# W_out stage: the products with z's high part for all four batches first, then those with its low part

## The chip, the cores and the metric

The kernel runs on one core of a Trainium2 chip. The metric is the device time of one execution in microseconds (us), the median of the runs shown. TensorE's clock has two levels, 1.2 and 2.4 GHz; the profile gives the granted clock as a share of the higher one.

## The reference, cut to what matters

Two layers are added to x, each as a residual. The first is a gated state-space block: after a convolution, a layer norm and a scan over time, its last line is the product that this case is about.

```python
y = ys.transpose(1, 0, 2) + D * xn
return y * jax.nn.silu(gate) @ W_out.T        # y, gate: (64, 128, 1024); W_out: (512, 1024)
...
x = x + _L0_cond_ref(x, cond_2048, ...)       # the scan layer, ends in W_out
x = x + _L1_cond_ref(x, ..., cond_2048, 16)   # attention with 16 heads
```

## The kernel before, in words

The kernel has stages in a fixed order, with a barrier between them: coefficients, front (W_in, convolution, norm), projections, scan (which writes y and the gate to HBM), merge (this case), attention. Each engine has its own instruction queue, written out by hand, and semaphores order the engines among each other. An engine takes its instructions strictly in order: one that waits holds up all behind it.

`merge` computes x2 = x + (y * gate) W_out for 64 batches of 128 rows. It works in 16 quads of four batches (index q; q = 2 to 14 are in a loop, the others are unrolled) and, inside a quad, in 8 chunks of 128 channels (index c). For each chunk:

- TensorE's `turn` transposes y of the four batches into one of two banks `side` (four small matmuls, line 1063). It is issued two chunks ahead of the products.
- VectorE's `gated` multiplies by the gate and writes z (line 1107).
- ScalarE's `split` writes `z_high`, z rounded to the fast format (line 1141).
- VectorE's `rest` writes `z_low` = z - z_high (line 1111). Its semaphore is `z_split`; that of z_high is `z_high_ready`.
- TensorE's `products` multiplies (lines 1078 to 1080). A full-precision product is made of three fast ones: z_high w_high, z_low w_high and z_high w_low. They are added in PSUM, in a bank `sums[b]` of each batch b, over the 8 chunks of the quad. So a chunk has 12 products. z is the stationary operand, of which 128x128 are loaded before each product, and W_out the moving one, 512 columns wide.

At c = 7 the last product of batch b raises `sum_ready`. VectorE's `add_x` waits for it, adds x and writes x2 (line 1118), which raises `x2_done`. The bank `sums[b]` is then free, and the first product of batch b in the next quad waits for that. VectorE's order around the change of a quad is fixed: gated of chunk 1, add_x of batch 0, rest of chunk 1, add_x of batches 1, 2 and 3, gated of chunk 2. In the first quad it also makes w_low, a chunk at a time. Meanwhile GpSimd splits the five attention weights (lines 1049 and 1052), once, near the stage's start. ScalarE's queue stores x2.

Of the kernel before, what the change touches and what calls it, by code (L numbers as in the profile page):

```python
# [22 lines left out]
NB, S, D, DI, NS = 64, 128, 512, 1024, 16  # L23
NP = 3 * NS
NQ = NB // 4
KC, DC = D // P, DI // P
# [47 lines left out]
def reached(engine, semaphore, value):  # L74

    if not (isinstance(value, int) and value <= 0):
        engine.wait_ge(semaphore, value)
# [891 lines left out]
def merge(nc, d, k):  # L969
# [3 lines left out]
    with ExitStack() as ctx:  # L973
        m = Memory(nc, ctx, "me_")
        w_high = m.sb("w_high", [P, DC, D], F32R)
        w_raw, w_low = m.twice("w_raw", "w_low", [P, DC, D])
# [3 lines left out]
        z_high, z_low = (m.sb(n, [P, 4, 4 * S], F32R) for n in ("z_high", "z_low"))  # L980
# [3 lines left out]
        sums = [m.ps(f"sums{b}", [P, D]) for b in range(4)]  # L984
        names = """wout_loaded wout_high wout_low weights_loaded weight_high weight_low yT_ready z_ready z_split sum_ready x2_done
            rows_ready rows_copied rows_out scale_kept""".split()
        s = {n: m.sem(n) for n in names}
        y_loaded, x_loaded, x2_out = ([m.sem(f"{n}{i}") for i in range(2)] for n in ("y_loaded", "x_loaded", "x2_out"))
        z_high_ready = m.sem("z_high_ready")
# [4 lines left out]
        def quads(engine, step):  # L994

            step(0)
            step(1)
            with engine.Fori(2, NQ - 1) as q:
                step(q)
            step(NQ - 1)  # L1000

        def is_last(q):
            return isinstance(q, int) and q == NQ - 1
# [50 lines left out]
        @block.tensor  # L1054
        def _(pe):
            def turn(q, c):

                n = DC * q + c
                if c % 4 == 0:
                    pe.wait_ge(y_loaded[c // 4], 16 * q + 16)  # L1060
                reached(pe, s["z_ready"], n - 1)
                for b in range(4):
                    mm = pe.transpose(side[c % 2][:, b], y[:, c // 4, b, c % 4 * P:(c % 4 + 1) * P], k["ident"][:])
                mm.then_inc(s["yT_ready"], 1)

            def products(q, c):

                first = isinstance(q, int) and q == 0
                pe.wait_ge(s["z_split"], DC * q + c + 1)
                if first:  # L1070
                    pe.wait_ge(s["wout_low"], c + 1)
                for b in range(4):
                    if c == 0:
                        reached(pe, s["x2_done"], 4 * q - 4 + b + 1)
                        if first and b < 3:
                            pe.wait_ge(s["rows_copied"], 1)
                    cols = slice(b * S, (b + 1) * S)
                    pe.matmul(sums[b][:], z_high[:, c % 4, cols], w_high[:, c], start=c == 0, stop=False)  # L1078
                    pe.matmul(sums[b][:], z_low[:, c % 4, cols], w_high[:, c], start=False, stop=False)  # L1079
                    mm = pe.matmul(sums[b][:], z_high[:, c % 4, cols], w_low[:, c], start=False, stop=c == DC - 1)  # L1080
                    if c == DC - 1:
                        mm.then_inc(s["sum_ready"], 1)

            for kind in range(3):
                for c in range(KC):
                    mm = pe.transpose(sums[kind][0:NB, c * P:(c + 1) * P], k["scales"][:, kind + 1, c], k["ident"][:])
            mm.then_inc(s["rows_ready"], 1)
            turn(0, 0)
            turn(0, 1)

            def step(q):
                for c in range(DC):
                    if c < DC - 2:
                        turn(q, c + 2)
                    elif not is_last(q):
                        turn(q + 1, c + 2 - DC)
                    products(q, c)
            quads(pe, step)
# [776 lines left out]
```

## Time and profile before

| | |
|---|---|
| time, median of 3 runs | 3791.94 us (3787.96 to 3793.8) |
| the profiled execution | 3789.0 us |
| its span | 3787.4 us |
| mean granted TensorE clock | 0.971 |
| TensorE busy (matmul) | 3527.4 us, 93% |
| VectorE / ScalarE / GpSimd busy | 76% / 38% / 43% |
| first to last product of the merge stage (line 1078) | 2053.6 to 2477.3 us |

Times inside the trace are microseconds from the start of the span. PE is TensorE's matmul, PEld its load of the stationary operand (it lies beside the matmul before), DVE is VectorE, ACT ScalarE, POOL GpSimd. A matmul's duration in the rows is its time through the pipeline; how fast they follow each other is read from their starts. In square brackets at a row's end stand the idle time of the engine before it and what ended that.

### The profile page before, as it was taken

The page shows a single profiled execution, that of the slowest core. Times are in us where ns is not written, and L with a number is a line of the kernel's source. Part 1 is how long each engine was busy: PE and PEld are TensorE (multiplying, and loading weights), DVE is VectorE, ACT ScalarE, POOL GpSimd, SP SyncE. Part 2 cuts the span into 40 slices and gives each one's busy share as a digit, 9 for nine tenths or more (in the row PEclk, how much of TensorE's full clock was granted, in tenths as well). Part 3 has the DMA queues.
Part 4 walks back from the last instruction along what each step waited for, and adds up shares of the span by engine and source line. Part 5 has one row for each costly group of instructions (what it writes and reads, how often), then busy time and mean ns, then how long its engine had stood idle before and what let it go on. Part 6 is the DMA issues. An engine that isn't in the chain of part 4 may idle for free. (4 is left out here: it accounts for less than half of the span.)

```text
span 3787.4 us, 63995 instructions
## 1 busy us (share of the span) xinstructions
PE 3527.4 (93%) x21992; PEld 2199.5 (58%) x21992; DVE 2867.5 (76%) x3425; ACT 1434.5 (38%) x3671; POOL 1620.9 (43%) x1323
## 2 busy tenths in 40 slices
PE   6999994599999999999998999979999999999997
PEld 5767763333333333333334788867777777777776
DVE  6898886699999999999997655546555565555654
ACT  3887875111111111111111112235555555555554
POOL 0888887266566666666663300012222222221221
PEclk9999996699999999999998999989999999999999
DMA  2454545578888888888886676633233232232321
GB/s 97 174 187 169 182 172 219 110 183 191 187 187 201 187 187 190 186 187 202 185 189 244 210 255 249 239 107 103 84 89 102 88 103 81 90 102 88 101 67 55
DMA packets 296204, 589.85 MB, mean 156 GB/s; under 512 B 62208, under 2 KB 111984, under 8 KB 278128
## 3 DMA queue, kind: packets, MB, share of 16 engines
q1 hardware_dynamic: 243312, 487.05, 47.1%
q10 hardware_dynamic: 47616, 83.91, 7.3%
q0 software_dynamic: 5120, 16.78, 1.1%
q8 instruction: 101, 1.65, 0.2%
q14 instruction: 55, 0.45, 0.0%
HBM read 399.88 MB, written 187.70 MB: 155 GB/s over the span
## 5 line engine op out<-in xcount | busy, mean ns | idle before, releaser
L923 DVE CUSTOM_DVE_ANT_0 sc_state<-sc_state,sc_bx_ps,sc_kc 128x1024 f32<-128x1024 f32 x1016 | 1285.1, 1340 | 8.6 <-PE sc_bx_ps L852 7.3
L880 PE MATMUL sc_y_ps<-sc_state,sc_c_cols 128*32 128x512 f32 x4088 | 545.5, 606 | 1.8 <-POOL sc_c_cols L822 1.8
L852 PEld LDWEIGHTS sc_bx_ps<-sc_x_rows,sc_b_rows 48*128 48x128 bf16 x2048 | 98.1, 92 | 649.3 <-DVE sc_state L923 386.7
L852 PE MATMUL sc_bx_ps<-sc_x_rows,sc_b_rows 48*128 48x512 bf16 x2048 | 400.3, 388 | 35.2 <-POOL sc_b_rows L814 32.1
L955 ACT ACTIVATE sc_gate<-sc_gate_ps 128x512 f32<-128x512 f32 x128 | 76.7, 599 | 935.7 <-issue 855.7
L1555 ACT ACTIVATE at_probs<-at_scores,at_less 128x128 f32<-128x128 f32 x1024 | 363.5, 402 | 83.1 <-DVE at_less L1666 83.1
L319 DVE SCALAR_TENSOR_TENSOR fr_conv<-fr_xr_ps,conv_w,fr_conv 128x508 f32<-128x508 f32 (+2 forms) x384 | 283.7, 742 | 56.8 <-ACT fr_conv L375 46.9
L1299 POOL TENSOR_TENSOR scales<-scales,at_x 128x512 f32<-128x512 f32 x64 | 81.2, 1269 | 501.5 <-DVE scales L1686 501.5
L814 POOL TENSOR_TENSOR sc_b_rows<-sc_b_rows,sc_mask 112x1024 bf16<-112x1024 bf16 x128 | 271.0, 2139 | 54.2 <-DMA sc_b_rows<-bparts 54.1
L1290 POOL TENSOR_TENSOR at_norm<-at_var,powers 128x1 f32<-128x1 f32 x64 | 41.5, 648 | 552.1 <-DVE at_var L1638 551.8
L1555 ACT ACTIVATION_READ_ACCUMULATOR at_probs<-at_scores,at_less 128x1 f32 x1024 | 247.7, 242 | 0.0
L822 POOL TENSOR_TENSOR sc_c_cols<-head_mask,sc_kc 128x128 f32<-128x128 f32 x256 | 94.2, 399 | 333.0 <-DMA sc_kc<-chunks 332.7
L806 POOL TENSOR_TENSOR sc_y<-sc_y_raw,sc_dx 128x512 f32<-128x512 f32 x128 | 164.1, 1282 | 149.1 <-ACT sc_y_raw L934 107.7
L1078 PE MATMUL me_sums<-me_w_high,me_z_high 128*128 128x512 f32 x512 | 212.9, 416 | 13.7 <-DVE me_z_low L1111 8.8
L1306 POOL TENSOR_TENSOR at_result<-at_result,scales 128x512 f32<-128x512 f32 x64 | 87.7, 1370 | 290.3 <-DVE at_result L1691 290.3
L1141 ACT ACTIVATE me_z_high<-me_z 128x512 fp32r<-128x512 f32 x128 | 81.3, 636 | 334.3 <-DVE me_z L1107 334.3
L1080 PE MATMUL me_sums<-me_w_low,me_z_high 128*128 128x512 f32 x512 | 202.2, 395 | 0.0
L1079 PE MATMUL me_sums<-me_w_high,me_z_low 128*128 128x512 f32 x512 | 202.0, 395 | 0.0
L866 PE MATMUL sc_gate_ps<-sc_x_high,wg_high 128*128 128x512 f32 x512 | 188.7, 450 | 0.2 <-ACT sc_x_high L962 0.2
L462 POOL TENSOR_TENSOR fr_parts<-fr_rest,fr_parts 128x1024 bf16<-128x1024 f32 x64 | 151.9, 2374 | 80.0 <-ACT fr_parts L413 80.0
L1664 DVE TENSOR_REDUCE at_largest<-at_scores 128x16 f32<-128x2048 f32 x64 | 146.1, 2283 | 46.0 <-PE at_scores L1408 45.9
L1676 DVE TENSOR_TENSOR at_probs<-at_probs,at_recip 128x1024 f32<-128x1024 f32 x128 | 175.0, 1367 | 4.4
(270 smaller groups left out, 7510.1 us busy)
## 6 DMA issues: line engine op xcount, KB each, us to landing
sc_x_rows<-xparts SPq DMA_DIRECT2D x384, 256.0 KB, 7.5
xparts<-fr_parts SPq DMA_DIRECT2D x384, 128.0 KB, 1.7
xn<-fr_xn SPq DMA_DIRECT2D x64, 512.0 KB, 2.6
sc_dx<-xn SPq DMA_DIRECT2D x256, 128.0 KB, 9.0
gate<-sc_gate ACTq DMA_DIRECT2D x128, 256.0 KB, 6.2
y<-sc_y ACTq DMA_DIRECT2D x256, 128.0 KB, 4.4
me_y<-y SPq DMA_DIRECT2D x32, 1024.0 KB, 9.3
me_gate<-gate SPq DMA_DIRECT2D x64, 512.0 KB, 7.1
```

What stands on the lines that cost most here:

```text
L319: op = nc.vector.scalar_tensor_tensor(out=conv[:, c % 2, :, i:], in0=xr_ps[c % 3][:, :, 0:S - i], scalar=k["conv_w"][:, c, 3 - i:4 - i], i ...
L806: nc.gpsimd.tensor_tensor(y[:, u], y_raw[:, u], dx[:, par, u], ALU.add).then_inc(y_added, 1)
L814: op = nc.gpsimd.tensor_tensor(b_rows[:, par, g], b_rows[:, par, g], over(mask[:].unsqueeze(1), [ROWS, TB, P]), ALU.mult)
L852: mm = pe.matmul(bx_ps[g][:, dh * 512:(dh + 1) * 512], b_rows[rows, par, g, t], x_rows[rows, par, g, t * 512:(t + 1) * 512], start=True, s ...
L866: mm = pe.matmul(gate_ps[c % 2][:], w[:, part % KC, c * P:(c + 1) * P], x[:, half, part % KC], start=part == 0, stop=part == 11)
L880: mm = pe.matmul(y_ps[t // 4][rows, :], c_cols[:, at_par, g, t], state[:, t % 2, g, dh * 512:(dh + 1) * 512], start=t % 4 == 0, stop=t % 4 ...
L923: op = nc.vector._custom_dve(bass.dve_ops.TENSOR_ADD_SAT, out=state[:, t % 2, g], in0=over(zero[:], [P, DI]) if n % NTB == 0 and t == 0 el ...
L1078: pe.matmul(sums[b][:], z_high[:, c % 4, cols], w_high[:, c], start=c == 0, stop=False)
L1079: pe.matmul(sums[b][:], z_low[:, c % 4, cols], w_high[:, c], start=False, stop=False)
L1080: mm = pe.matmul(sums[b][:], z_high[:, c % 4, cols], w_low[:, c], start=False, stop=c == DC - 1)
L1555: op = nc.scalar.activation(probs[:, b % 2, j, i * S:(i + 1) * S], scores[:, j, i], ACT.Exp, bias=less[:, i, j:j + 1], accum_out=total[:, ...
L1676: nc.vector.tensor_tensor(part, part, over(recip[:, b % 2, heads].unsqueeze(3), [P, 2, 4, S]), ALU.mult).then_inc(s["p_done"], 1)
```

## The change

The same 12 products of a chunk are made, in another order, and the wait is split. Before: for each batch the three products, behind one wait for z_low. Now: behind a wait for z_high, for each batch the two products with z_high; then a wait for z_low, and the product with z_low for each batch. The last product of each batch, which raises `sum_ready` at c = 7, is now the one with z_low. No other engine's code is changed.

```diff
             def products(q, c):
 
                 first = isinstance(q, int) and q == 0
-                pe.wait_ge(s["z_split"], DC * q + c + 1)
+                pe.wait_ge(z_high_ready, DC * q + c + 1)
                 if first:
                     pe.wait_ge(s["wout_low"], c + 1)
                 for b in range(4):
@@ -1076,8 +1076,10 @@
                             pe.wait_ge(s["rows_copied"], 1)
                     cols = slice(b * S, (b + 1) * S)
                     pe.matmul(sums[b][:], z_high[:, c % 4, cols], w_high[:, c], start=c == 0, stop=False)
-                    pe.matmul(sums[b][:], z_low[:, c % 4, cols], w_high[:, c], start=False, stop=False)
-                    mm = pe.matmul(sums[b][:], z_high[:, c % 4, cols], w_low[:, c], start=False, stop=c == DC - 1)
+                    pe.matmul(sums[b][:], z_high[:, c % 4, cols], w_low[:, c], start=False, stop=False)
+                pe.wait_ge(s["z_split"], DC * q + c + 1)
+                for b in range(4):
+                    mm = pe.matmul(sums[b][:], z_low[:, c % 4, b * S:(b + 1) * S], w_high[:, c], start=False, stop=c == DC - 1)
                     if c == DC - 1:
                         mm.then_inc(s["sum_ready"], 1)
```

TensorE, one chunk inside a quad (four transposes, then the 12 products), before:

```order
L1063 MATMUL me_side<-ident,me_y 128x128 x4
L1078 MATMUL me_sums<-me_w_high,me_z_high 128x512
L1079 MATMUL me_sums<-me_w_high,me_z_low 128x512
L1080 MATMUL me_sums<-me_w_low,me_z_high 128x512
L1078 MATMUL me_sums<-me_w_high,me_z_high 128x512
L1079 MATMUL me_sums<-me_w_high,me_z_low 128x512
L1080 MATMUL me_sums<-me_w_low,me_z_high 128x512
```

and the first six are followed by the same three for each of the two batches left. The same chunk with the change:

```order
L1063 MATMUL me_side<-ident,me_y 128x128 x4
L1078 MATMUL me_sums<-me_w_high,me_z_high 128x512
L1079 MATMUL me_sums<-me_w_low,me_z_high 128x512
L1078 MATMUL me_sums<-me_w_high,me_z_high 128x512
L1079 MATMUL me_sums<-me_w_low,me_z_high 128x512
L1078 MATMUL me_sums<-me_w_high,me_z_high 128x512
L1079 MATMUL me_sums<-me_w_low,me_z_high 128x512
L1078 MATMUL me_sums<-me_w_high,me_z_high 128x512
L1079 MATMUL me_sums<-me_w_low,me_z_high 128x512
L1082 MATMUL me_sums<-me_w_high,me_z_low 128x512 x4
```

The last product of batch 0 was the third of the chunk and is now the ninth; that of batch 3 is the twelfth in both. Batch 1's first product was the fourth and is now the third, batch 3's was the tenth and is now the seventh.

VectorE at the change of a quad inside the loop, before (the change leaves it as it is; only line numbers grow by two). ISA and REGISTER_ALU are the sequencer's own work for a wait whose value is in a register:

```order
L1107 TENSOR_TENSOR me_z<-me_side,me_gate 128x512
L1115 ISA
L1116 ISA
L1118 TENSOR_TENSOR me_x<-me_sums,me_x_in 128x512
L1111 TENSOR_TENSOR me_z_low<-me_z,me_z_high 128x512
L1115 REGISTER_ALU
L1118 TENSOR_TENSOR me_x<-me_sums,me_x_in 128x512
L1115 REGISTER_ALU
L1118 TENSOR_TENSOR me_x<-me_sums,me_x_in 128x512
```

Nothing moved here: the add of batch 0 still stands ahead of z_low of chunk 1 and of the other three adds.

## Rows read from the trace of the kernel before

**Rows 1.** Windows: PE, PEld, DVE, ACT, POOL busy (count), PEclk, DMA share, GB/s.

```profile
2100.00:2105.00 5.00, 3.79 (x17) 2.97 (x18) 4.30 (x4) 0.64 (x1) 4.92 (x3) 1.00 0.46 162
2120.00:2122.00 2.00, 2.00 (x5) 1.16 (x6) 2.00 (x4) 0.00 (x0) 0.00 (x0) 0.52 0.00 0
2130.00:2480.00 350.00, 348.12 (x1741) 288.39 (x1739) 181.21 (x271) 68.03 (x107) 0.00 (x0) 1.00 0.67 236
```

**Rows 2.** Waits of TensorE from 2040 to 2490: total us, times, longest.

```profile
PE me_sums L1078 <- DVE me_z_low L1111: 8.8, 5, 5.1
PE me_side L1063 <- DMA me_y<-y: 5.8, 2, 3.5
PE me_sums L1078 <- DVE me_x L1118: 4.9, 2, 2.7
```

**Rows 3.** Timeline of TensorE at a quad's change: start us, us, instruction.

```profile
2169.51 0.48 PE L1078 MATMUL me_sums<-me_w_high,me_z_high 128*128 128x512 f32 x1
...
2170.06 0.40 PE L1080 MATMUL me_sums<-me_w_low,me_z_high 128*128 128x512 f32 x1
...
2171.44 0.39 PE L1080 MATMUL me_sums<-me_w_low,me_z_high 128*128 128x512 f32 x1
...
2172.35 0.60 PE L1063 MATMUL me_side<-ident,me_y 128*128 128x128 f32 x4
2172.70 0.48 PE L1078 MATMUL me_sums<-me_w_high,me_z_high 128*128 128x512 f32 x1
...
2173.49 0.39 PE L1078 MATMUL me_sums<-me_w_high,me_z_high 128*128 128x512 f32 x1
...
2174.18 0.39 PE L1078 MATMUL me_sums<-me_w_high,me_z_high 128*128 128x512 f32 x1
...
2174.63 0.39 PE L1080 MATMUL me_sums<-me_w_low,me_z_high 128*128 128x512 f32 x1
2174.86 0.39 PE L1078 MATMUL me_sums<-me_w_high,me_z_high 128*128 128x512 f32 x1
```

**Rows 4.** Timeline of VectorE at the same quad's change.

```profile
2169.79 0.69 DVE L1107 TENSOR_TENSOR me_z<-me_side,me_gate 128x512 f32<-128x512 f32 x1 [1.11 <-PE me_side L1063]
2170.66 0.69 DVE L1118 TENSOR_TENSOR me_x<-me_sums,me_x_in 128x512 f32<-128x512 f32 x1 [0.18 <-PE me_sums L1080]
2171.27 0.68 DVE L1111 TENSOR_TENSOR me_z_low<-me_z,me_z_high 128x512 fp32r<-128x512 f32 x1
2171.86 1.88 DVE L1118 TENSOR_TENSOR me_x<-me_sums,me_x_in 128x512 f32<-128x512 f32 x3
```

**Rows 5.** Timeline of TensorE in the first three quads.

```profile
2053.60 0.79 PE L1078 MATMUL me_sums<-me_w_high,me_z_high 128*128 128x512 f32 x1 [5.08 <-DVE me_z_low L1111]
...
2077.26 0.66 PE L1063 MATMUL me_side<-ident,me_y 128*128 128x128 f32 x4 [2.35 <-DMA me_y<-y]
...
2087.24 0.50 PE L1078 MATMUL me_sums<-me_w_high,me_z_high 128*128 128x512 f32 x1 [2.21 <-DVE me_x L1118]
...
2100.67 0.50 PE L1078 MATMUL me_sums<-me_w_high,me_z_high 128*128 128x512 f32 x1 [1.09 <-DVE me_z_low L1111]
2101.00 0.39 PE L1079 MATMUL me_sums<-me_w_high,me_z_low 128*128 128x512 f32 x1
...
2119.85 0.62 PE L1078 MATMUL me_sums<-me_w_high,me_z_high 128*128 128x512 f32 x1 [2.69 <-DVE me_x L1118]
...
2121.25 0.79 PE L1078 MATMUL me_sums<-me_w_high,me_z_high 128*128 128x512 f32 x1
```

**Rows 6.** Timeline of VectorE around the change to quad 2.

```profile
2114.91 3.69 DVE L1111 TENSOR_TENSOR me_z_low<-me_z,me_z_high 128x512 fp32r<-128x512 f32 x1 [0.70 <-ACT me_z_high L1141]
...
2119.12 0.68 DVE L1118 TENSOR_TENSOR me_x<-me_sums,me_x_in 128x512 f32<-128x512 f32 x1
...
2120.51 1.88 DVE L1118 TENSOR_TENSOR me_x<-me_sums,me_x_in 128x512 f32<-128x512 f32 x3
```

**Rows 7.** Timeline of the stage's end, VectorE.

```profile
2476.12 2.73 DVE L1118 TENSOR_TENSOR me_x<-me_sums,me_x_in 128x512 f32<-128x512 f32 x4 [4.00 <-PE me_sums L1080]
```

## The prediction

> **What bounds the kernel now.** I read the windows of the merge stage first. From 2130 to 2480 TensorE is busy for 348.12 of 350 us, at full clock, while VectorE is busy for about half of them [rows 1]. So whatever delays TensorE there is paid in full, and nothing is to be gained but by making TensorE's own work shorter. The change leaves that work alone: 12 products a chunk before and after.
>
> Then the waits. In the whole stage TensorE waits 8.8 us for z_low (5 times), 4.9 us for add_x (2 times) and 5.8 us for y from memory (2 times) [rows 2]. All of these lie before 2122: from 2130 on there is none. So the wait that the change shortens exists only in the first two quads, and the other 13 changes of a quad run without a stall, by a slack that I have to measure.
>
> **The slack at the change of a quad.** The timelines of TensorE and VectorE at one change, the one at 2172; all 12 inside the loop (into quads 3 to 14) look like it, and that into quad 15 differs only by some 0.15 us in the first add. Before the change [rows 3, 4]:
>
> - The third product of chunk 7 (2170.06) completes batch 0, and its add starts at 2170.66, 0.60 later: 0.40 for the product, the rest hand-over and the sequencer's work for register waits.
> - z_low follows 0.61 later, then three adds of 0.69 that start 0.60 apart (three in 1.88): ends at 2172.55, 2173.14 and 2173.74.
> - TensorE has its four transposes at 2172.35 and wants the banks of batches 0 to 3 at 2172.70, 2173.49, 2174.18 and 2174.86. The adds are done at 2171.35 and the three times above. Slack: 1.35, 0.94, 1.04, 1.12 us.
>
> With the change two things eat that slack. The sum of batch 0 is complete with the ninth product instead of the third: 2171.44 instead of 2170.06, 1.38 us later, and VectorE's whole chain is tied to it, since the add of batch 0 stands first in its queue. And TensorE comes to batches 1, 2 and 3 one, two and three products earlier, that is 0.23, 0.46 and 0.69 us (0.23 a product: from first to ninth 1.93 us, of which the first takes 0.32, seven spacings). The need is 1.38, 1.61, 1.84 and 2.07 against a slack of 1.35, 0.94, 1.04, 1.12. It is negative for all four.
>
> **One change of a quad, step by step.** The chain on VectorE shifts by 1.38: adds end at 2172.73, 2173.93, 2174.52, 2175.12. From the end of an add to TensorE's start are 0.05 us (2119.12 + 0.68 against 2119.85) [rows 5, 6]. A product behind a real wait is followed by the next only after 0.33 (2100.67 to 2101.00) [rows 5], since its load isn't hidden. So: batch 0 at 2172.78, its second product 2173.11; batch 1 would come at 2173.34 but waits until 2173.98, second 2174.31; batch 2 would come at 2174.54, waits until 2174.57, second 2174.90; batch 3 would come at 2175.13, waits until 2175.17, second 2175.50; the first z_low product (the ninth) at 2175.73. Before, the ninth started at 2174.63 [rows 3]. Loss: **1.10 us**. The z_low wait itself is long fulfilled (z_low of chunk 0 is made a chunk ahead). VectorE's later z of chunk 2 (about 1.4 us later) isn't missed: TensorE wants it only with chunk 2's products, two chunks on. Behind the waiting product stand the transposes of chunk 3, which only move with it. SP's queue: the loads of x wait for the adds and so go out 1.4 us later, the gates behind them too; their need is most of a quad away (a quad is 8 chunks of 3.19 us, 2169.51 to 2172.70), so that costs nothing.
>
> 13 such changes (into quads 3 to 15): 13 x 1.10 = **14.3 us**.
>
> **The first two quads.** Here GpSimd works beside VectorE and a z_low takes 3.69 us instead of 0.68 [rows 6, 4], so VectorE paces the stage and TensorE waits for z_low. The change does take these waits away: after the last of them TensorE has four products left instead of 12, and gets 8 x 0.23 = 1.84 us ahead. But what comes next is quad 2's first product, which waits for add_x of batch 0 (2119.12 + 0.68, TensorE at 2119.85, after 2.69 us of idle time), and that add stands behind the slow z_low of 2114.91 [rows 5, 6]. VectorE's time there doesn't depend on TensorE. So the 1.84 us become a longer wait: 4.5 instead of 2.69. Gain 0. The next add (2120.51 + 0.68) lets batch 1 go at 2121.25 in both cases, with two products made in the stall instead of three: loss one product, **0.2 us**. The same loss at the change into quad 1 (2087.24) [rows 5] is about 0.5 with the hand-overs of the later batches, and TensorE's waits behind it (1.09 at 2100.67 the first) swallow it.
>
> **The start.** The first products needn't wait for z_low (0.68), so they start some 0.6 us earlier than 2053.60; the wait for y that ends at 2077.26 after 2.35 us of idle time takes it back [rows 5], since that transfer comes when it comes. I take 0 (bounds: -0.7 and 0).
>
> **The end.** The four last adds start at 2476.12 and take 2.73 [rows 7]. Now the first starts 1.38 later, at 2477.50, and they end 3 x 0.60 + 0.69 = 2.49 after it: 2479.99 instead of 2478.85. The last store, the barrier and attention come that much later: **1.1 us**.
>
> **Sum.** 14.3 + 0.2 + 1.1 = 15.6 us. The profiled execution took 3789.0 us (span 3787.4), so it becomes 3804.6. The median shown lies 2.9 above the profiled one: 3791.9 + 15.6 = **3807.5 us**, 0.41% slower.
>
> **Bounds of what no row shows.** (1) The hand-overs at batches 2 and 3: if their loads stay hidden, a change costs 0.9 us and the sum is 13.0; if each wait costs 0.1 more, and the z_low wait in the middle of a chunk another 0.1, it is 1.4 and the sum 19.5. (2) Two products in a row with the same stationary operand: no row has that. All spacings are 0.23, which is above the 0.213 of 512 columns at 2.4 GHz. If the second of each pair fell to that, 512 x 0.015 = 7.7 us would come back, net 7.9. I take 0: the operand is loaded again each time and the load is already beside a product. The Trainium skill (TensorE: Matmul & The Clock Gate, section Back-to-back issue gap) gives about 216 ns for such a gap in isolation; by it, 512 x 0.012 = 6 us would be the most. The trace's own gap is 0.23.
>
> **The clock.** TensorE runs at 0.52 right after the idle time that ended at 2119.85, and at 1.00 in the window with the wait of 1.09 at 2100.67 [rows 1, 5]. The new stalls are of 0.64 at most, one every 25 us, so I keep 1.00. The low stretch at 2120 follows a longer idle time now and may last a few products more: up to 2 us. A page of the Trainium skill speaks against it: TensorE: Matmul & The Clock Gate (section A second HAM failure mode: psum-queue depth-cycling), which describes a kernel that cycled through PSUM banks, whose small idle times between groups made the clock fall and rise. Here the four z_low products each go to another bank, behind a stall. In this trace products change bank every third one at spacings of 0.23 and the clock stays at 1.00.
>
> **Rivals.**
>
> - *Forecast, 0.83.* The adds gate each new quad; 3807.5, own range 3802 to 3814 with the bounds of (1), the 2 us of the clock and some 2 us between runs.
> - *Hidden after all, 0.09.* The slack is eaten but the stalls come back: the repeated operand gives most of its 7.7 us and the hand-overs stay hidden, or VectorE's chain isn't tied to the ninth product by all of 1.38. 13.0 - 7.7 = 5.3: 3797. For it speaks only that no row shows the pair.
> - *Faster, 0.04.* The removed z_low waits are worth what the list says, 8.8 us [rows 2]: 3783. It takes that quad 2's first product starts before 2119.85, and that the later changes don't stall. Against it: 5.08 of the 8.8 us stand before the stage's first product [rows 5], of which no more than one z_low (0.68) can go, and the rest ends in the wait for add_x. It decides from the point where the adds end before TensorE comes to them, that is where the chain moves by less than 0.7.
> - *The clock falls at each change of a quad, 0.04.* At half clock a product takes 0.43 (512 columns at 1.2 GHz) instead of 0.23. At 2120 the low stretch fills at least the window of 2 us [rows 1]; I estimate twice that, nine products, 1.8 us, and 13 times that is 23 us: 3831. The trace keeps 1.00 through a wait of 1.09. By the rule of the Trainium skill named above it would go this way.
>
> A measurement of this kernel can tell about 0.2% (7.6 us) from no change. Slower by more: 0.87 (forecast, clock). Within: 0.09. Faster: 0.04. The range of 3800 to 3814 holds the forecast's own and reaches down to half of the pair's gain.
>
> **What would show it.** In the new trace: TensorE's waits for add_x go from 2 to some 15 or more lines of the list, with a total of some 12 to 18 us plus the longer wait at 2119.85, which itself stays where it is; waits for z_low shrink; the first add at a change starts 0.60 after the chunk's ninth product; the ninth product of a quad's first chunk starts 1.1 later after the transposes; from 2130 to the end of the stage TensorE is no longer busy throughout; attention starts some 15 us later. The prediction is wrong if the spacing inside a pair is below 0.22, if the clock falls, or if add_x starts before the ninth product's end plus hand-over.

## The result

| | before | with the change |
|---|---|---|
| time, median | 3787.4 us (6 runs, 3785.9 to 3793.8) | 3809.3 us (6 runs, 3803.2 to 3811.0) |
| profiled execution, span | 3787.4 us | 3809.3 us |
| ratio of the times | | 1.0051, 95% interval 1.0039 to 1.0063 |
| the same, measured a second time | 3788.0 us | 3807.4 us, ratio 1.0042 (1.0029 to 1.0056) |
| merge stage, start of its first matmul to start of its last add | 2039.2 to 2478.2: 439.0 us | 2043.8 to 2498.7: 454.9 us |

The kernel became slower by 0.4 to 0.5%, and both medians lie inside the forecast range. The ratios in the table are not the quotients of the medians, which differ by 21.9 and 19.4 us (0.58 and 0.51%). In the two traces the merge stage itself grew by 15.9 us (16.0 by the ends before rounding); 4.6 us of the difference of the spans lie ahead of the stage and 1.4 behind it, in code that the change leaves alone.

The windows of the kernel after, with the columns of [rows 1] (busy time and count of PE, PEld, DVE, ACT and POOL, then the granted clock, the DMA share and GB/s):

```profile
2120.00:2124.00 4.00, 0.13 (x2) 0.00 (x0) 4.00 (x3) 0.00 (x0) 2.84 (x1) 1.00 0.00 0
2125.00:2126.00 1.00, 0.59 (x2) 0.00 (x0) 1.00 (x3) 0.00 (x0) 0.00 (x0) 0.50 0.00 0
2130.00:2480.00 350.00, 343.99 (x1684) 275.53 (x1683) 175.30 (x263) 66.47 (x105) 0.00 (x0) 1.00 0.66 236
```

TensorE was busy for 348.12 of these 350 us before, the rest being the stage's end, and is now busy for 343.99 of a stretch that lies wholly inside the stage. The count of matmuls fell from 1741 to 1684. The clock is at 1.00 through all of this last stretch. The list of waits of TensorE, as in [rows 2], from 2040 to 2500:

```profile
PEld me_sums L1078 <- DVE me_x L1120: 28.6, 44, 4.8
...
PE me_sums L1078 <- DVE me_x L1120: 13.3, 16, 4.5
...
PE me_side L1063 <- DMA me_y<-y: 6.4, 2, 3.8
...
PE me_sums L1078 <- ACT me_z_high L1143: 4.5, 1, 4.5
...
PE me_sums L1082 <- DVE me_z_low L1113: 1.8, 2, 1.3
```

The wait for z_low fell from 8.8 to 1.8 us, but 5.1 of the 8.8 stood ahead of the stage's first product, which now waits 4.5 us for z_high: both together went from 8.8 to 6.3 us. The wait for add_x went from 2 to 16 times. And the line of the operand's load (PEld), the first of the list, has 44 times, about three a change of a quad; from 2130 to 2480, with its 13 changes, it has 39, and the matmul's own wait 13. That is where the rest of the loss stands: in the rows below, the products whose load waited are shown with a longer spacing and, at batches 2 and 3, without any wait.

One change of a quad on TensorE, the one at 2178, which answers to [rows 3]:

```profile
2177.62 1.07 PE L1082 MATMUL me_sums<-me_w_high,me_z_low 128*128 128x512 f32 x4
2178.53 0.60 PE L1063 MATMUL me_side<-ident,me_y 128*128 128x128 f32 x4
2178.96 0.50 PE L1078 MATMUL me_sums<-me_w_high,me_z_high 128*128 128x512 f32 x1
2179.29 0.40 PE L1079 MATMUL me_sums<-me_w_low,me_z_high 128*128 128x512 f32 x1
2180.16 0.50 PE L1078 MATMUL me_sums<-me_w_high,me_z_high 128*128 128x512 f32 x1 [0.47 <-DVE me_x L1120]
2180.49 0.40 PE L1079 MATMUL me_sums<-me_w_low,me_z_high 128*128 128x512 f32 x1
2180.75 0.50 PE L1078 MATMUL me_sums<-me_w_high,me_z_high 128*128 128x512 f32 x1
2181.09 0.40 PE L1079 MATMUL me_sums<-me_w_low,me_z_high 128*128 128x512 f32 x1
2181.35 0.50 PE L1078 MATMUL me_sums<-me_w_high,me_z_high 128*128 128x512 f32 x1
2181.69 0.39 PE L1079 MATMUL me_sums<-me_w_low,me_z_high 128*128 128x512 f32 x1
2181.92 1.09 PE L1082 MATMUL me_sums<-me_w_high,me_z_low 128*128 128x512 f32 x4
```

The loads of the stationary operand for the first products of batches 2 and 3 in it:

```profile
2180.75 0.19 PEld L1078 LDWEIGHTS me_sums<-me_w_high,me_z_high 128*128 128x128 f32 x1 [0.30 <-DVE me_x L1120]
2181.35 0.19 PEld L1078 LDWEIGHTS me_sums<-me_w_high,me_z_high 128*128 128x128 f32 x1 [0.30 <-DVE me_x L1120]
```

And VectorE, as in [rows 4]:

```profile
2178.21 0.69 DVE L1120 TENSOR_TENSOR me_x<-me_sums,me_x_in 128x512 f32<-128x512 f32 x1 [1.55 <-PE me_sums L1082]
2178.82 0.68 DVE L1113 TENSOR_TENSOR me_z_low<-me_z,me_z_high 128x512 fp32r<-128x512 f32 x1
2179.42 1.88 DVE L1120 TENSOR_TENSOR me_x<-me_sums,me_x_in 128x512 f32<-128x512 f32 x3
```

The ninth product of the old quad's last chunk starts at 2177.62, and the add of batch 0 waits for it (1.55 us of idle time, 0.18 before) and starts 0.59 later. The add's end, 2178.90, lets TensorE go at 2178.96. The second add ends at 2180.11 and TensorE goes at 2180.16. By the spacing before the change it would have gone at 2179.52: it is 0.64 late, of which the row marks 0.47 as idle, since it counts from the end of the product before and not from when the next could follow. Batches 2 and 3 are each held up by a few hundredths and show as a spacing of 0.26 where 0.23 is usual, with 0.34 behind it. The ninth product of the new quad comes 3.39 us after the transposes (2178.53 to 2181.92); it was 2.28 before (2172.35 to 2174.63) [rows 3]. The loss of a change is 1.11 us. (Into quad 15, which is unrolled, it is 0.95: the first add there starts 0.43 after its product and not 0.59.)

### The profile page after: what moved, and what is told of

Same layout as the page of the kernel before. It is cut to its first block and busy times, and to the rows that moved or that the text cites. A ratio compares the mean times of both kernels' runs of the same rounds, so it can differ in the third digit from the quotient of the medians.

```text
span 3809.3 us, 63995 instructions
## 1 busy us (share of the span) xinstructions
PE 3542.1 (93%) x21992; PEld 2200.5 (58%) x21992; DVE 2867.2 (75%) x3425; ACT 1431.1 (38%) x3671; POOL 1620.9 (43%) x1323
## 5 line engine op out<-in xcount | busy, mean ns | idle before, releaser
L1078 PE MATMUL me_sums<-me_w_high,me_z_high 128*128 128x512 f32 x512 | 218.6, 427 | 17.8 <-DVE me_x L1120 13.3
L866 PE MATMUL sc_gate_ps<-sc_x_high,wg_low 128*128 128x512 f32 x512 | 174.1, 422 | 0.0
```

Source lines behind the costliest of these rows:

```text
L866: mm = pe.matmul(gate_ps[c % 2][:], w[:, part % KC, c * P:(c + 1) * P], x[:, half, part % KC], start=part == 0, stop=part == 11)
```

## The experiments

Each of them ran on the chip beside the kernel before, and the us given behind a ratio are its distance from 1 times the time before. "Stage" is the length of the merge stage as in the table above, from the one profiled execution of each; "loss of a change" is how much later than 2.28 us after its transposes the ninth product of a quad's first chunk starts, around 2180, inside the loop.

| run | ratio to before (95%) | stage, against 439.0 | loss of a change | expected: change, all |
|---|---|---|---|---|
| the change, again | 1.0042 (1.0029 to 1.0056) | +17.0 | 1.11 | 1.10, +15.6 |
| chunk 7 in the old order | 1.0003 (0.9994 to 1.0012) | +0.4 | 0.00 | 0, 0 |
| chunk 7 alone in the new order | 1.0027 (1.0018 to 1.0036) | +9.2 | 0.60 | 0.60, +8.9 |
| z_low ahead of the first add | 1.0020 (1.0011 to 1.0029) | +10.1 | 0.51 | 0.51, +8.5 |
| all adds wait for the twelfth product | 1.0063 (1.0049 to 1.0077) | +26.7 | 1.79 | 1.79, +25.3 |
| before, weights split in paced pieces | 0.9974 (0.9963 to 0.9985) | -12.6 | 0.00 | -10.4 |
| the change, paced | 1.0023 (1.0014 to 1.0032) | +5.9 | 1.11 | 1.10, +7.2 |
| chunk 7 old, paced | 0.9969 (0.9957 to 0.9981) | -9.5 | 0.00 | -10.4 |

### Chunk 7 in the old order, the others in the new

Against the kernel before, cut:

```diff
+                grouped = c < DC - 1
+                pe.wait_ge(z_high_ready if grouped else s["z_split"], DC * q + c + 1)
...
+                    if grouped:
+                        pe.matmul(sums[b][:], z_high[:, c % 4, cols], w_low[:, c], start=False, stop=False)
+                        continue
...
+                if not grouped:
+                    return
+                pe.wait_ge(s["z_split"], DC * q + c + 1)
...
```

> The new order in chunks 0 to 6 of every quad, the old order (three products a batch behind z_low) in chunk 7 alone. My theory (the adds gate the next quad because the sums of chunk 7 complete later): batch 0's sum is complete with the third product again, so only the earlier arrival of batches 1 to 3 is left, 0.23, 0.46 and 0.69 us against a slack of 0.94, 1.04 and 1.12. No stall: time within 0.5 us of before, ratio 1.000, TensorE idle for nothing at the changes into quads 3 to 15. Rival (the new order costs by itself: the second wait in a chunk, the pair with one stationary operand, four banks in turn): 15 of 16 parts of it are still there, so some +14 to +17 us, ratio 1.004.

Measured: 1.0003, no difference. The change of a quad on TensorE (its products with z_high w_low are at L1081, those with z_low at L1091):

```profile
2174.39 0.60 PE L1063 MATMUL me_side<-ident,me_y 128*128 128x128 f32 x4
2174.74 0.48 PE L1079 MATMUL me_sums<-me_w_high,me_z_high 128*128 128x512 f32 x1
2175.06 0.39 PE L1081 MATMUL me_sums<-me_w_low,me_z_high 128*128 128x512 f32 x1
...
2176.67 1.07 PE L1091 MATMUL me_sums<-me_w_high,me_z_low 128*128 128x512 f32 x4
```

The ninth product comes 2.28 us after the transposes, exactly as before the change, though batches 1 to 3 are reached earlier. From the first transposes after quad 2's first chunk to the last chunk's ninth product both traces take 352.6 us. So the new order in seven chunks of eight costs nothing: not its second wait, not the pair with one operand, not the four banks in turn. (The expectation's "15 of 16 parts" should have been seven in eight; the rival then gives some +14 us, and is as far off.) The whole loss stands in chunk 7.

### Chunk 7 alone in the new order

The same code with `grouped = c == DC - 1`.

> The new order in chunk 7 of every quad alone, the old order in the other seven. My theory: VectorE's chain moves by 1.38 us but TensorE comes to the banks as late as before: batch 0 waits 0.08, batch 1 0.41 and a load of 0.1, batches 2 and 3 nothing. That is 0.60 us a change, 13 x 0.60 = 7.8, and 1.1 at the stage's end: +8.9 us, ratio 1.0024, with the ninth product of chunk 0 at 2.88 us after its transposes (2.28 before, 3.39 with the whole change). Rival (the order costs by itself): one chunk in eight has it, some +2 us, ratio 1.0005.

Measured: 1.0027 (+10.2 us; expected +8.9, which is inside the interval). TensorE at the change:

```profile
2177.49 0.60 PE L1063 MATMUL me_side<-ident,me_y 128*128 128x128 f32 x4
2177.92 0.50 PE L1079 MATMUL me_sums<-me_w_high,me_z_high 128*128 128x512 f32 x1
...
2179.12 0.50 PE L1079 MATMUL me_sums<-me_w_high,me_z_high 128*128 128x512 f32 x1 [0.23 <-DVE me_x L1129]
...
2180.37 0.39 PE L1084 MATMUL me_sums<-me_w_low,me_z_high 128*128 128x512 f32 x1
```

The ninth product stands 2.88 us after the transposes, the number that was written down. With the run above this splits the 1.10 us in two: the later sums of chunk 7 cost 0.60, and the earlier arrival at batches 1 to 3, which costs nothing alone, adds 0.50 once that slack is gone.

### z_low ahead of the first add on VectorE

Against the changed kernel:

```diff
                 for c in range(DC):
                     gated(q, c)
-                    if c == 1 and not first:
-                        add_x(q - 1, 0)
...
                     rest(q, c)
                     if c == 1 and not first:
-                        for b in range(1, 4):
+                        for b in range(4):
                             add_x(q - 1, b)
```

> The whole change, and in VectorE's order z_low of chunk 1 stands ahead of add_x of batch 0, so that it fills the time in which VectorE waits for the ninth product. My theory: the adds of batches 1 to 3 end 0.60 us earlier; a change then costs 0.51 instead of 1.10: 13 x 0.51 = 6.6, plus 0.8 at quad 2 (the add of batch 0 now stands behind one more instruction where GpSimd slows VectorE) and 1.1 at the end: +8.5 us, ratio 1.0022. Rival (the order costs by itself, or z_low is what TensorE waits for): as the whole change, some +16 us, ratio 1.004.

Measured: 1.0020 (+7.6 us; +8.5 expected). The loss of a change is 0.51, as expected: z_low now fills part of the time in which VectorE waits. So about half of the loss depends on where VectorE's order puts its add, with TensorE's order left as it is. In the profiled execution the stage grew by 10.1 us, more than expected, and the surplus lies in the first quads:

```profile
2085.98 0.77 PE L1078 MATMUL me_sums<-me_w_high,me_z_high 128*128 128x512 f32 x1 [3.00 <-DVE me_x L1120]
...
2120.02 0.79 PE L1078 MATMUL me_sums<-me_w_high,me_z_high 128*128 128x512 f32 x1 [5.48 <-DVE me_x L1120]
2123.60 1.91 PE L1082 MATMUL me_sums<-me_w_high,me_z_low 128*128 128x512 f32 x4
```

Behind idle times of 3.00 and 5.48 us TensorE ran at the low clock (four products in 1.91 us instead of 1.07). The granted clock was 0.50 from about 2085 to 2092, where the kernel before has none of it, and from about 2119 to 2126, where it has it from 2120.1 to 2123.5. I had priced the wait there and not the clock behind it.

### A larger dose: all adds wait for the twelfth product

Against the changed kernel:

```diff
-                for b in range(4):
+                for b in (3, 2, 1, 0) if c == DC - 1 else range(4):
                     mm = pe.matmul(sums[b][:], z_low[:, c % 4, b * S:(b + 1) * S], w_high[:, c], start=False, stop=c == DC - 1)
...
-                dv.wait_ge(s["sum_ready"], 4 * q + b + 1)
+                dv.wait_ge(s["sum_ready"], 4 * q + 4)
```

> The whole change, and VectorE's adds all wait for the twelfth product of chunk 7 (whose last four go to batches 3, 2, 1, 0), so the chain of adds starts 0.69 us later still: a larger dose of the suspected cost. My theory: a change costs 1.10 + 0.69 = 1.79 us, 13 x 1.79 = 23.3, plus 0.2 at quad 2 and 1.8 at the end: +25.3 us, ratio 1.0067. Rival (the order costs by itself): as the whole change, some +16 us, ratio 1.004.

Measured: 1.0063 (+23.9 us). TensorE:

```profile
2179.65 0.60 PE L1063 MATMUL me_side<-ident,me_y 128*128 128x128 f32 x4
2180.76 0.50 PE L1078 MATMUL me_sums<-me_w_high,me_z_high 128*128 128x512 f32 x1 [0.51 <-DVE me_x L1120]
...
2181.96 0.50 PE L1078 MATMUL me_sums<-me_w_high,me_z_high 128*128 128x512 f32 x1 [0.47 <-DVE me_x L1120]
...
2183.72 1.09 PE L1082 MATMUL me_sums<-me_w_high,me_z_low 128*128 128x512 f32 x4
```

The ninth product comes 4.07 us after the transposes, so a change loses 1.79, as expected. Three products' time more of delay (0.69) costs 0.68 more: past the slack the loss follows the delay one to one.

### The change once more

No edit.

> The changed kernel itself once more, to tell 15.6 from 19 to 22 us. In the two traces the merge stage grew by 16.0 us, and 4.6 us of the difference of the spans lie ahead of the stage, in code that the change leaves alone. My theory: those 4.6 us are spread between executions, and the ratio comes out nearer to 1.0042 than to 1.0051. Rival (something ahead of the stage is slower each time, for instance by the code's place): 1.0055.

Measured: 1.0042. The start of the merge stage lay between 2038.1 and 2043.8 us in the ten profiled executions of this study, whose code ahead of that stage is the same, at 2040.6 in this one. So the 4.6 us ahead of the stage in the first comparison lie within the spread between executions, and nothing shows them to be an effect of the change. That the stage was 1.1 us longer here than in the first execution of the changed kernel comes mostly from the clock: the low stretch at quad 2 lasted from about 2121.5 to 2128.3, against 2125.0 to 2128.4. So it reached into chunk 1 of quad 2, from whose first transposes on this execution took 0.9 us longer than the first.

### The weights' split in paced pieces

The last three runs take away what makes VectorE slow in the first quads. GpSimd's ten long instructions become 40 pieces of a quarter, each let go by a z_low:

```diff
+            places = [DC * q + c for q in range(1, 9) for c in range(2, DC)]
             for i, (src, (high, raw, low)) in enumerate(attention_weights):
...
+                for c in range(KC):
+                    at = 2 * (KC * i + c)
+                    pool.wait_ge(s["z_split"], places[at] + 1)
+                    nc.gpsimd.tensor_tensor(high[:, c], raw[:, c], over(k["powers"][:, 3:4], [P, D]), ALU.mult).then_inc(s["weight_high"], 1)
+                    pool.wait_ge(s["weight_high"], KC * i + c + 1)
+                    pool.wait_ge(s["z_split"], places[at + 1] + 1)
+                    nc.gpsimd.tensor_tensor(low[:, c], raw[:, c], high[:, c].bitcast(F32), ALU.subtract).then_inc(s["weight_low"], 1)
```

(`places` lists the chunks 2 to 7 of the quads from 1 on; the 40 pieces take those of quads 1 to 7.) On the kernel before:

> The kernel before, with GpSimd's split of the attention weights cut into 40 pieces of a quarter each, each let go by z_low of a chunk in chunks 2 to 7 of quads 1 to 7, so that a piece runs in VectorE's idle time and not beside a z_low. The work is the same. My theory: z_low takes 0.69 throughout, and TensorE's waits for z_low and for add_x in quads 1 and 2 go: 1.09 + 0.55 + 1.53 + 0.51 + 2.21 + 2.69, and the low clock after the last (nine products at 0.20 more, 1.8): 10.4 us less, ratio 0.9973. Rival (TensorE's waits are only moved, since every z_low in five quads now has GpSimd at work near it): within 2 us of before.

Measured: 0.9974, faster by some 10 us, and the stage by 12.6. VectorE's z_low (all 128 of them: min, median, max in ns) and the windows of that kernel:

```profile
L1115 DVE TENSOR_TENSOR me_z_low<-me_z,me_z_high x128: 681/693/695, 2051.6 to 2458.2; 128x512 fp32r<-128x512 f32 x128
```

```profile
2080.00:2120.00 40.00, 40.00 (x201) 33.15 (x200) 22.32 (x34) 8.24 (x13) 10.36 (x9) 1.00 0.72 255
```

No z_low is longer than 0.695 us, and TensorE is busy throughout where it had waited for z_low and add_x. Its waits for both are gone, but for the first product of the stage (5.1 us). Of the 2.2 us by which the stage gained more than expected, 0.8 are a shorter wait for y (5.0 against 5.8). The rest is, by my estimate, what the list of waits understates. It counts from the end of the work before, and the next product could have followed 0.17 us earlier behind a product (0.40 long, spacing 0.23) and 0.25 behind four transposes (0.60 long, 0.35 to the next product). For the six waits that went this makes 1.0 to 1.5 us.

On the changed kernel:

> The whole change with the same paced split of the weights. My theory: the first quads run like the others, so all 15 changes of a quad cost 1.10 us, 16.5, and the end 1.1, while the 10.4 us of the collisions go: +7.2 us against before, ratio 1.0019; the earlier start of the first products stays lost in the wait for y. Rival (the new order pays once VectorE is not slowed, since its z_low wait comes later): no slower than the kernel before with paced weights, ratio 0.997.

Measured: 1.0023 against before, 18.5 us longer in the stage than the kernel before with the same pacing (expected 17.6). The waits for add_x, which are now 15 of nearly one length:

```profile
PE me_sums L1082 <- DVE me_x L1124: 6.9, 15, 0.5
```

With VectorE undisturbed the new order pays nothing, and costs at all 15 changes.

With chunk 7 in the old order and the others in the new:

> The new order in chunks 0 to 6, the old one in chunk 7, with the paced split of the weights: the version without either cost. My theory: the new order gives nothing where no z_low is late, so it is the kernel before with paced weights: -10.4 us, ratio 0.9973. Rival (splitting the wait gives something at the stage's start, where the first product now waits for z_high alone): 0.6 us less than that.

Measured: 0.9969 (0.9957 to 0.9981), against 0.9974 (0.9963 to 0.9985) for the kernel before with paced weights: the same. The rival's 0.6 us are less than these times can tell. In the trace the first product does start 0.6 us earlier, and it is lost again. In this profiled execution the stage was even 3.1 us longer: the waits for y took 6.8 us against 5.0, and behind the longer of them (3.98 us) TensorE ran at a granted clock of 0.50 from 2076 to 2082, while the kernel with which it is compared kept 1.00 behind one of 2.10. The waits for y added up to between 5.0 and 7.2 us in the executions of this study.

## Why the prediction was right

- **The slack at a change of a quad** (1.35, 0.94, 1.04, 1.12 us against a need of 1.38 to 2.07): shown. Either part of the need alone gives 0.00 and 0.60, both give 1.11, a larger dose 1.79, each within 0.01 us of what was written down ahead.
- **13 x 1.10 = 14.3 us**: from the first transposes after quad 2's first chunk to the last chunk's ninth product the two traces differ by 14.4 us. Twelve changes lost 1.10 to 1.11 us, the one into quad 15 0.95.
- **First quads**: the prediction had the z_low waits turn into a longer wait for add_x, 4.5 us instead of 2.69. The trace has 4.51. The loss there was 0.28 instead of 0.2, and another 0.2 us had been lost by then, since the add came that much later after the stage's start. It is shown from the other side too: with the collisions gone, the new order has nothing to win.
- **Start**: the first product waits 4.5 us for z_high instead of 5.08 for z_low, and the next wait, for y, takes it back. The transposes behind that wait came 38.4 us after the stage's start, against 38.0 before, so nothing was gained; over all executions of this study it was 37.5 to 38.4.
- **End**: 1.10 us against 1.1 (the last adds run from 2496.93 to 2499.41, against 2476.12 to 2478.85 [rows 7], with 19.46 us between the two ninth products).
- **Sum**: 15.6 predicted; 15.9 and 17.0 in the stage of two executions. In the time, 1.0051 and 1.0042, where 15.6 us are 1.0041. That the level of 3807.5 us came out within 2 us of both medians (3809.3 and 3807.4) is partly luck. It was counted from 3791.9, and more executions put the kernel before at 3787.4 and 3788.0. So the medians grew by 21.9 and 19.4 us, not by 15.6. What lies above the stage's 16 to 17 us is not accounted for by any term; the starts of the stage alone spread over 5.7 us.
- **Low clock**: the rule of the Trainium skill (TensorE: Matmul & The Clock Gate, section A second HAM failure mode) speaks of banks in turn with small idle times. The trace doesn't bear it out here: 1.00 from 2130 to 2480, with 13 changes of a quad in it. The low stretch at 2120 was allowed up to 2 us more; in the first execution it was as long as before (3.4 us), in the second it cost 0.9 us.
- **What was off**: I expected the wait for add_x at 12 to 18 us in TensorE's list plus the long one. It is 13.3 with the long one (4.5), so 8.8 without. The loss is as large as predicted; but of the 1.11 us of a change only 0.47 is marked as a wait. The rest is the 0.17 that this mark leaves out, spacings of 0.33 and 0.26, and a start 0.08 late.

## What to carry to other kernels

An order that lets a consumer start earlier also decides when each producer's last piece is done. Ask who waits for the last product of a group, and what the first product of the next group waits for: here a regrouping that shortened one wait took 1.38 us out of a slack of about 1 us at another. A wait that the change removes is worth nothing while the same slow engine holds the next one; take away what makes the engine slow. And the list of a matmul's waits understates a loss made of late operand loads (here it marks 6.0 us of what 13 changes lost, some 14.3): compare the start of the same instruction relative to a fixed one.

## What the runs showed of the hardware

- VectorE's z_low, with both inputs in SBUF, took 0.69 us alone and up to 4.09 beside GpSimd (5.01 in the run with chunk 7 in the old order), while z and add_x, which read one of their two inputs from PSUM, stayed at 0.67 to 0.69. In the kernel after:

```profile
2118.37 0.68 DVE L1109 TENSOR_TENSOR me_z<-me_side,me_gate 128x512 f32<-128x512 f32 x1
2119.74 3.64 DVE L1113 TENSOR_TENSOR me_z_low<-me_z,me_z_high 128x512 fp32r<-128x512 f32 x1 [0.70 <-ACT me_z_high L1143]
```

```profile
2117.98 4.86 POOL L1052 TENSOR_TENSOR Ww_low<-Ww_raw,Ww_high 128x2048 fp32r<-128x2048 f32 x1
```

This z_low ends 0.54 us after the GpSimd instruction beside it. The Trainium skill (GPSIMD Engine Reference, section Specifications) says that the two engines share their SBUF interfaces and contend where VectorE has two SBUF inputs; these rows agree.
- The low clock set in behind the idle time in some executions and inside it in another. Worked out from windows of 1 us, the granted clock went to the low level at about 2120.1 before and 2125.0 after (1.00 and then 0.54; 0.99 and then 0.50). That is 0.2 and 0.3 us behind the start of the product that ended the idle time of 2.69 and of 4.51 us. In the run with z_low ahead of the first add it fell during the idle times, at about 2085.1 (0.56 in the window from 2085) and 2119.3 (0.63 in that from 2119), that is 0.9 and 0.8 us ahead of the products behind 3.00 and 5.48 us. Idle times of 2.21 us before and 2.65 us after left it at 1.00. So the length of a pause alone doesn't tell when the clock falls.
- Two products in a row with the same stationary operand follow each other at 0.23 us, as products with different ones do (2176.24, 2176.47, 2176.70, 2176.93 in the kernel after).
